# DLRM tower on one core: more tables looked up from on-chip copies, and tile 1's gram placed between tile 0's layers

## The edit

- Nine tables are looked up for all samples, and a tenth for tiles 2 and 3 (`LOOK_FROM`); 66 gathers remain instead of 78.
- A table's load is split into two DMAs, of 112 and of 13 partitions; three tables are held instead of five; high and low parts and one-hot matrices have two buffers each instead of three.
- `feats` holds all four tiles, and a look-up is copied from PSUM right into it; `early` and its copies are gone, and the turned dense feature stays in `dense_t`.
- A look-up multiplies all eight high chunks first and starts when half of the one-hot matrix is there; the low chunks follow.
- Layer 1, 2 and 3 write to three free banks, which look-ups and transposes share in a fixed order (`START`, `FILL`). The gram of tile 1 runs between the layers of tile 0 (`JOINED`).
- The gram's stationary operand is 123 columns wide instead of 128, and the draws read 27 partitions instead of 32.
- The weights of layers 1 and 2 are loaded after table 5 instead of after the last table, and an early ScalarE instruction brings in its function table.

```diff
-EARLY = 5
-LATE = 3
-LATE_FROM = 2
-LATE_AT = ((0, 1), (0, 3), (1, 1))
-RING = 3
-HOTS = 3
-LOADED = 5
+USED = (SPG - 1) * PAD + SLOTS
+LOOK_FROM = (0,) * 9 + (2,)
+LOOKUPS = len(LOOK_FROM)
+FIRST = LOOK_FROM.count(0)
+RING = 2
+HOTS = 2
+LOADED = 3
+FREE_BANKS = 3
+START = ((DENSE,), (LOOK, 0), (LOOK, 1), (TURN, 0, 0), (LOOK, 2), (TURN, 0, 1), (LOOK, 3), (TURN, 0, 2), (LOOK, 4),
+         (TURN, 0, 3), (TURN, 0, 4), (LOOK, 5), (LOOK, 6), (TURN, 1, 0), (LOOK, 7), (TURN, 1, 1), (LOOK, 8), (TURN, 1, 2))
+FILL = {(0, "gram"): ((TURN, 1, 3), (TURN, 1, 4)), (0, "l2"): ((TURN, 2, 0),),
+        (1, "pairs"): ((TURN, 2, 1),), (1, "l2"): ((TURN, 2, 2),), (1, "end"): ((LOOK, 9), (TURN, 2, 3)),
+        (2, "gram"): ((TURN, 3, 0),), (2, "l2"): ((TURN, 3, 1),), (2, "end"): ((TURN, 3, 2), (TURN, 3, 3))}
+JOINED = (0,)
...
-                sp.dma_start(look_ids_sb[:, i, :], look_ids[i].partition_broadcast(P)).then_inc(look_ids_loaded[i], 16)
-                if i == EARLY + 1:
-                    sp.wait_ge(gathered[F - 1], 16)
+                sp.dma_start(look_ids_sb[:, i, samples_of(i)], look_ids[i, samples_of(i)].partition_broadcast(P)
+                             ).then_inc(look_ids_loaded[i], 16)
                 if i >= LOADED:
                     sp.wait_ge(lo_made, i - LOADED + 1)
-                sp.dma_start(look_sb[:, i % LOADED, :, :].rearrange("p k d -> p (k d)"),
-                             tables[i].rearrange("(p k) d -> p (k d)", k=LC)).then_inc(look_loaded[i], 16)
+                table = tables[i].rearrange("(p k) d -> p (k d)", k=LC)
+                for a, b in ((0, WIDE), (WIDE, LP)):
+                    sp.dma_start(look_sb[a:b, i % LOADED, :, :].rearrange("p k d -> p (k d)"), table[a:b, :]
+                                 ).then_inc(look_loaded[i], 16)
...
             def look_up(i):
-                for k in range(LC):
-                    for part in (look_hi, look_lo):
+                claim(place(LOOK, i))
+                pe.wait_ge(hi_made, i + 1)
+                for part, made in ((look_hi, hi_made), (look_lo, lo_made)):
+                    if part is look_lo:
+                        pe.wait_ge(lo_made, i + 1)
+                    for k in range(LC):
+                        if part is look_hi and k == 0:
+                            pe.wait_ge(hot_made, 2 * i + 1)
+                        if part is look_hi and k == HALF:
+                            pe.wait_ge(hot_made, 2 * i + 2)
...
             for t in range(TILES):
+                if t - 1 not in JOINED:
+                    gram(t, range(UNITS))
+                fill(FILL.get((t, "gram"), ()))
+                layer1_dense(t)
+                if t in JOINED:
+                    gram(t + 1, range(0, 2))
+                turn_pairs(t)
+                fill(FILL.get((t, "pairs"), ()))
+                if t in JOINED:
+                    gram(t + 1, range(2, UNITS))
+                layer1_pairs(t)
+                fill(FILL.get((t, "l1"), ()))
+                layer2(t)
+                fill(FILL.get((t, "l2"), ()))
+                layer3(t)
+                fill(FILL.get((t, "end"), ()))
...
             def keep_look(i):
-                act.wait_ge(looked, i + 1)
-                nc.scalar.copy(early[:, 1 + i, look_samples(i)], look_bank(i)).then_inc(look_kept, 1)
-            def place_early(t):
-                nc.scalar.copy(feats[:, :, :, 0:n].rearrange("p q s f -> p s q f"),
-                               early[:, 0:n, t * P:(t + 1) * P].rearrange("p f (s q) -> p s q f", s=SPG)
-                               ).then_inc(early_placed, 1)
+                act.wait_ge(filled, place(LOOK, i) + 1)
+                first = LOOK_FROM[i]
+                nc.scalar.copy(feats[:, first:, :, :, 1 + i].rearrange("p t q s -> p t s q"),
+                               look_bank(i).rearrange("p (t s q) -> p t s q", t=TILES - first, s=SPG)
+                               ).then_inc(kept, 1)
```

More of the change, by code:

```diff
@@ L34 @@
 UNIT = 2 * GPB
+UNITS = GROUPS // UNIT
 SPAN = SLOTS // 2 + 1
@@ L37, with place, looked_slots @@
 PAIR_TILES = [(a, min(a + P, PAIRS)) for a in range(0, PAIRS, P)]
-EARLY = 5
-LATE = 3
-LATE_FROM = 2
-LATE_AT = ((0, 1), (0, 3), (1, 1))
-LOOKUPS = EARLY + LATE
-RING = 3
-HOTS = 3
-LOADED = 5
-AHEAD = ((1, 1, 1, 1, 2), (1, 1, 1, 1, 1), (1, 1, 1, 1, 1))
-WARM = 26
-BEHIND = 1
-GAP_CHUNKS = (4, 4)
+LOOK_FROM = (0,) * 9 + (2,)
[4 more added lines that the diff above has]
+LOADED = 3
+WARM = 26
+FREE_BANKS = 3
+DENSE, LOOK, TURN = "dense", "look", "turn"
+START = ((DENSE,), (LOOK, 0), (LOOK, 1), (TURN, 0, 0), (LOOK, 2), (TURN, 0, 1), (LOOK, 3), (TURN, 0, 2), (LOOK, 4),
[4 more added lines that the diff above has]
+JOINED = (0,)
+PLACES = START + tuple(what for at in sorted(FILL, key=lambda at: (at[0], ("gram", "pairs", "l1", "l2", "end").index(at[1])))
+                       for what in FILL[at])
+def place(*what):
+    return PLACES.index(what)
+def looked_slots(t):
+    return sum(first <= t for first in LOOK_FROM)
 def look_rows(vocabulary):
@@ L186, in dlrm_tower @@
         l2_done = sem("l2_done")
-        h2_kept = [sem(f"h2_kept_{m}") for m in range(C2)]
+        h2_kept = sem("h2_kept")
         l3_done = sem("l3_done")
@@ L190, in dlrm_tower, with free_bank, samples_of @@
         y_stored = sem("y_stored")
[L192 to L203, removed]
-        def look_bank(i):
[L207 to L217, removed]
+        def free_bank(n):
+            return n % FREE_BANKS if n < len(START) else FREE_BANKS - 1
+        def samples_of(i):
+            return slice(LOOK_FROM[i] * P, B)
+        def look_bank(i):
+            return free_ps[:, free_bank(place(LOOK, i)), 0:B - LOOK_FROM[i] * P]
         def draw_block(copy, u, s):
-            at = slice(s * PAD, (s + 1) * PAD)
+            at = slice(s * PAD, s * PAD + SLOTS)
             bank = (u % 2) * (UNIT // GPB)
@@ L280, in _ @@
                         if t >= 1:
[L282 removed]
+                            pool.wait_ge(gathered[f - FIRST], t * 16)
                         if t >= 2:
[L285 removed]
+                            pool.wait_ge(filled, place(TURN, t - 2, (f - looked_slots(t - 2)) // BATCH) + 1)
                         nc.gpsimd.indirect_dma_start(
[L287 removed]
+                            out=rows[:, t % 2, f - FIRST, :], out_offset=None, in_=tables[f],
@@ new lines, in look_up @@
+            def look_up(i):
+                claim(place(LOOK, i))
[8 more added lines that the diff above has]
+                            pe.wait_ge(hot_made, 2 * i + 2)
+                        if part is look_hi and k == LC - 1 and i < FIRST:
+                            pe.wait_ge(last_hot_made, i + 1)
@@ L313, in turn @@
             def turn(t, j):
-                if batches_before(t, j) >= 2:
-                    pe.wait_ge(kept, batches_before(t, j) - 1)
+                n = place(TURN, t, j)
+                claim(n)
                 for at, f in enumerate(BATCHES[t][j]):
-                    pe.wait_ge(gathered[f - EARLY], (t + 1) * 16)
-                    last = nc.tensor.transpose(turn_ps[:, turn_bank(t, j), at, :], rows[:, t % 2, f - EARLY, :],
-                                               ident[:])
@@ L322, in turn @@
[L322 to L329, removed]
+                    pe.wait_ge(gathered[f - FIRST], (t + 1) * 16)
+                    last = nc.tensor.transpose(free_ps[:, free_bank(n), at * P:(at + 1) * P],
+                                               rows[:, t % 2, f - FIRST, :], ident[:])
+                last.then_inc(filled, 1)
@@ new lines, in turn_dense, with fill @@
+            def turn_dense():
+                pe.wait_ge(dense_loaded, 16)
+                for t in range(TILES):
+                    last = nc.tensor.transpose(free_ps[:, free_bank(0), t * P:(t + 1) * P], dense_sb[:, t, :], ident[:])
+                last.then_inc(filled, 1)
+            def fill(steps):
+                for what in steps:
+                    if what[0] == LOOK:
+                        look_up(what[1])
+                    elif what[0] == TURN:
+                        turn(what[1], what[2])
@@ L331, in gram @@
+            def gram(t, units):
+                pe.wait_ge(kept, 1 + max(n for n, what in enumerate(PLACES) if what[:2] == (TURN, t)))
+                if LOOK_FROM.count(t):
+                    pe.wait_ge(kept, 1 + max(place(LOOK, i) for i in range(L) if LOOK_FROM[i] == t))
+                for u in units:
+                    if t * UNITS + u >= 2:
                         pe.wait_ge(drawn_dve, t * UNITS + u - 1)
@@ L335, in gram, with layer1_dense @@
                         at = i % GPB * SPG * SLOTS
-                        dst = gram_ps[:, (u % 2) * (UNIT // GPB) + i // GPB, at:at + SPG * SLOTS]
+                        dst = gram_ps[0:USED, (u % 2) * (UNIT // GPB) + i // GPB, at:at + SPG * SLOTS]
                         last = nc.tensor.matmul(dst.rearrange("p (s c) -> p s c", s=SPG),
```

(158 more changed lines are left out.)

130 lines of the change are left out of this document (61 added, 69 removed).

## The computation

```python
e = jnp.stack([tbl_0[ids[:, 0]], ..., tbl_25[ids[:, 25]]], axis=1)      # [512, 26, 128]
sd = jnp.einsum('bfd,bd->bf', e, dense)
ss = jnp.einsum('bfd,bgd->bfg', e, e)
iu, ju = jnp.triu_indices(26, k=1)
h = jnp.concatenate([dense, sd, ss[:, iu, ju], dense], axis=1)           # [512, 607]
h = jnp.maximum(h @ W_top1 + b_top1, 0.0)                                # W_top1 [607, 512]
h = jnp.maximum(h @ W_top2 + b_top2, 0.0)                                # W_top2 [512, 256]
y = h @ W_top3                                                           # W_top3 [256, 1]
```

## Where the time went without the edit

| what | value |
|---|---|
| time, median of 3 runs | 140.49 us (140.23 to 141.41) |
| span of the profiled execution, first to last instruction | 137.8 us |
| TensorE matmul busy | 109.1 us, 79% |
| VectorE busy | 68.0 us, 49% |
| ScalarE busy | 57.6 us, 42% |
| GpSimd busy (78 gathers) | 81.0 us, 59% |
| DMA moved | 13.52 MB, mean 98 GB/s |
| a cast to `look_hi`, a subtraction to `look_lo` | 1.05 us, 1.23 us |

### One profiled run, no edit

One profiled execution on the slowest core, in us unless ns is written; L12 is line 12 of the kernel. 1 busy time (PEld: TensorE's weight loads), 2 busy tenths in 40 slices (PEclk: granted clock), 3 DMA queues, 4 the chain that ended last, 5 costly groups with the idle time before them and its releaser, 6 DMA issues.

```text
span 137.8 us, 1924 instructions
## 1 busy us (share of the span) xinstructions
PE 109.1 (79%) x712; PEld 96.8 (70%) x712; DVE 68.0 (49%) x146; ACT 57.6 (42%) x90; POOL 81.0 (59%) x86
## 2 busy tenths in 40 slices
PE   5903897489958349669899999599999599994794
PEld 5802666367746239669889799499899498993792
DVE  1082929376490501736832149964145842368331
ACT  0073151619360871363481436537345853362001
POOL 3787877887777877787877787787777000000000
PEclk9985569977999755777999999999999999999689
DMA  3895547646468484442121222121122000000000
GB/s 53 186 236 177 193 157 219 204 160 182 151 204 246 148 249 148 159 138 62 40 59 40 57 57 61 39 57 56 39 62 57 19 5 0 0 0 0 0 5 1
DMA packets 7104, 13.52 MB, mean 98 GB/s; under 512 B 2191, under 2 KB 3215, under 8 KB 7095
## 3 DMA queue, kind: packets, MB, share of 16 engines
q1 hardware_dynamic: 4598, 8.28, 19.9%
q0 software_dynamic: 2496, 5.12, 13.9%
HBM read 13.39 MB, written 0.00 MB: 97 GB/s over the span
## 4 chain that ended last, share of the span: by engine, by line
PE 39%; DMA 20%; POOL 16%; DVE 12%; issue 7%; ACT 3%; SPq 0%; DVEq 0%
POOL rows L286 16%; PE gram_ps L337 14%; DMA look_sb<-tbl 14%; PE gram_ps L364 10%; DMA rows<-tbl,ids_sb 4%; DVE gram_sb L226 4%; PE look_ps L307 4%; PE pair_ps L376 3%; PE look_ps L376 3%; ACT gram_sb L226 2%; PE turn_ps L320 2%; DVE one_hot L432 2%; DVE look_lo L441 2%; DVE dots_pad L462 2%; DMA ids_sb<-ids 1%
## 5 line engine op out<-in xcount | busy, mean ns | idle before, releaser
L286 POOL DMA_INDIRECT rows<-tbl,ids_sb x78 | 80.2, 1028 | 25.1 <-issue 22.6
L337 PE MATMUL gram_ps<-feats 128*128 128x108 f32 x256 | 34.6, 302 | 4.6 <-ACT gram_sb L226 2.3
L337 PEld LDWEIGHTS gram_ps<-feats 128*128 128x128 f32 x256 | 33.7, 217 | 5.9 <-issue 4.7
L226 DVE COPY gram_sb<-gram_ps 32x216 f32<-32x216 f32 x32 | 16.6, 519 | 20.6 <-PE gram_ps L337 20.2
L432 DVE TENSOR_SCALAR one_hot<-look_ids_sb,row_of 125x512 fp32r<-125x512 int32 (+1 forms) x59 | 21.5, 434 | 5.6 <-DMA look_ids_sb<-look_ids 5.4
L226 ACT COPY gram_sb<-gram_ps 32x216 f32<-32x216 f32 x32 | 16.9, 528 | 16.8 <-PE gram_ps L337 16.6
L307 PE MATMUL look_ps<-one_hot,look_hi 125*128 125x512 f32 (+1 forms) x48 | 18.1, 397 | 4.3 <-ACT early L533 3.7
L513 ACT CAST look_hi<-look_sb 125x1024 fp32r<-125x1024 f32 x8 | 8.4, 1046 | 27.1 <-DMA look_sb<-tbl 27.1
L441 DVE TENSOR_TENSOR look_lo<-look_sb,look_hi 125x1024 fp32r<-125x1024 f32 x8 | 9.8, 1225 | 16.7 <-ACT look_hi L513 16.6
L307 PE MATMUL look_ps<-one_hot,look_lo 125*128 125x512 f32 (+1 forms) x48 | 17.4, 382 | 0.0
L307 PEld LDWEIGHTS look_ps<-one_hot,look_hi 125*128 125x128 f32 x48 | 10.5, 218 | 6.5 <-issue 5.1
(11 more groups left out here) (40 smaller groups left out, 80.7 us busy)
## 6 DMA issues: line engine op xcount, KB each, us to landing
look_sb<-tbl SPq DMA_DIRECT2D x8, 500.0 KB
look_ids_sb<-look_ids SPq DMA_DIRECT2D x8, 256.0 KB, 15.2
rows<-tbl,ids_sb POOLq DMA_INDIRECT x78, 5.3
wp_sb<-w_pairs SPq DMA_DIRECT2D x2, 256.0 KB
w_sb<-w SPq DMA_DIRECT2D x1, 512.0 KB
dense_sb<-dense SPq DMA_DIRECT2D x1, 256.0 KB, 10.5
wd_sb<-w_dense_a SPq DMA_DIRECT2D x1, 256.0 KB, 9.4
wd_sb<-w_dense_b SPq DMA_DIRECT2D x1, 256.0 KB, 17.1
```

Source lines behind the costliest of these rows:

```text
L226: return copy(dst, src)
L286: nc.gpsimd.indirect_dma_start(out=rows[:, t % 2, f - EARLY, :], out_offset=None, in_=tables[f], in_offset=bass.IndirectOffsetOnAxis(ap=id ...
L337: last = nc.tensor.matmul(dst.rearrange("p (s c) -> p s c", s=SPG), feats[:, q, :, :].rearrange("p s c -> p (s c)"), feats[:, q, :, 0:SLOT ...
```

## Measured

New time over old: 1.0254, so slower.

The changed kernel takes 146.0 us (median of 4 runs, 143.9 to 147.03) against 140.82 us of the kernel before on the same chip (4 runs). The ratio is 1.0254, 95% interval 1.0174 to 1.0334: slower by over 1%, with 2% inside the interval, where 131.5 us and a clear gain were forecast. The profiled execution took 144.99 us, with a span of 143.1 us.

The account below looks back on a forecast made before the run. Table loads were taken to bound the kernel until gram 0, then TensorE: 53.5 + 87.3 - 12.5 = 128.3 us of span, plus 2.7 outside it, 131 us; 131.5 us predicted for a slower start, range 126.5 to 138.

Parts of the forecast that it names:

- The sum, first stage: Start to gram 0: split loads even out the DMA engines, a table every 4.5 us, gram 0 at 53.5 us, 3 later.
- The step that failed: From gram 0 to the end of the span: 12.5 us come off the 87.3 us it took before.
- the second stage of 87.3 us: From gram 0's complete operand to the end of the span, taken as limited by TensorE; 12.5 us expected off.
- three half look-ups that become one: Look-ups after gram 0 starts: less TensorE work at 1.87 us per half look-up, 3.7 us saved.
- 1.3 for transposes: After gram 0 starts: two batches of tile 1's transposes move ahead and one goes, 1.3 us saved.
- gram 0 at full clock: Tile 0's gram: clock near full, where before it took some 14 us against 7.34, so 5 us saved.
- the weave: Tile 1's gram among tile 0's layers: hides one tile's draw, transpose and packing waits, 2.5 us saved.
- The named way to the other side: Table loads at the start: split no quicker, 6.2 us a table, gram 0 at 66 us, 143.5 us; slower given 0.12.

## Review

### Why the prediction was wrong

**The main cause of the outcome.** The change leaves part of the next tile's work for the end of a tile, where nothing else runs: the tenth table's one-hot matrix, low part and look-up and a batch of transposes after tile 1's layers (8.2 us between the last layer and gram 2, 0 before), and the last batches of transposes through one PSUM bank after tile 2's layers (4.2 us from layer 2 to gram 3, 0.84 before). The kernel before put such pieces singly between the gram, pairs and layers of a tile. With the one-hot matrix and low part made before tile 0, the look-up and transposes of both ends placed between the steps of tiles 1 and 2, and nothing else changed, the kernel took 133.5 us, 0.9406 of before (0.927 to 0.9541), where the change as it stands took 146.0 us, 1.0254 of before. From gram 0 on, that is 75.45 us instead of 88.6.

**The sum, first stage: right.** The forecast was a table every 4.5 us and gram 0 at 53.5 us, because a load of 125 partitions keeps only some of the DMA engines busy. Measured: tables 4.0 us apart, then one step of 8.9 us while the weights pass, gram 0 at 54.5 us. With a single load a table again, tables came 6.2 us apart, gram 0 at 75.4 us, and the kernel took 165.1 us. The Trainium skill, "DMA: Bandwidth & Descriptors", section "Why a DMA increments its semaphore by 16 and not by 1", says that a DMA runs on the largest number of engines up to 16 that divides the slowest dimension of both its sides. By that rule we estimate 5 engines for 125 partitions, 16 for 112 and 13 for 13. This case agrees as far as its views go, a DMA share of 0.54 with loads outstanding before and 1.06 after, though no view here tells the engines apart.

**The step that failed.** The prediction took 12.5 us off the second stage of 87.3 us: 3.7 for three half look-ups that become one, 1.3 for transposes, 5 for gram 0 at full clock, 2.5 for placing tile 1's gram between tile 0's layers (the weave). What failed is that the half look-up and the transposes that remain were priced at TensorE's time for them, 1.87 us and 0.44 us a batch, as if they still stood beside other work. The diff's table of fills (`FILL`) puts them at the ends of tiles, and there each piece costs its whole chain: VectorE's 3.3 us for the one-hot matrix and low part, TensorE's product, ScalarE's copy out of the bank (0.59 to 0.73 us), with TensorE idle while the others work. That made 8.2 us of what was priced at 2.3 (1.3 of them low clock, by the trace with a single load a table, where the same pause took 6.9 us). With the one-hot matrix and low part made early, alone, those 8.2 us became 4.7, and the kernel took 140.1 us, level with the 139.99 us of before on the same chip.

**The terms up to the end of tile 1's layers came true.** That stretch fell by 16.1 us, from 48.6 to 32.5, of which 2.3 are the look-up and transposes that merely moved behind it. Gram 0 and its draws took 14.5 us before (50.6 to 65.1) and 7.1 after, 7.4 us less where 5 were forecast, and only in part by the clock, the one reason given. In the kernel before, ScalarE waited for a late table's load before it drew the first products of gram 0 from PSUM, and TensorE waited for ScalarE:

```profile
57.46 1.04 ACT L513 CAST look_hi<-look_sb 125x1024 fp32r<-125x1024 f32 x1 [5.19 <-DMA look_sb<-tbl]
...
59.73 5.42 PE L337 MATMUL gram_ps<-feats 128*128 128x108 f32 x32 [2.34 <-ACT gram_sb L226]
```

With tile 1's gram put back behind tile 0's layers the stretch is 37.0 us, so the weave was worth 4.5 us by the traces and not 2.5, with 1.5 of it low clock.

**The clock added to the damage, by an amount that varies.** In the changed kernel's profile the granted clock was 0.72 during gram 2 (9.76 us) and 0.81 during gram 3 (8.78 us), a mix of the levels of 1.2 and 2.4 GHz, where the kernel before had 1.00 from gram 2 to gram 3 and took 7.34 us a gram. With idle transposes filling the same pauses both grams took 7.13 us, 4.3 us less together; in that run's own time nothing was resolved. The low clock does not follow such a pause every time: with a single load a table, gram 2 took 7.14 us behind a pause of 6.9 us that nothing filled, and with the packing copy's 28th column back, gram 3 took 7.14 us behind the same 4.2 us. So the pauses cost their own length in every profile that has them, and the 4.3 us are what low clock added in the profile of the changed kernel. The Trainium skill, "TensorE: Matmul & The Clock Gate", section "HAM oscillation — how this bites in real kernels", describes waits for transfers between short bursts of products, behind which every burst starts cold. Here the waits are for VectorE and ScalarE; grams 2 and 3 of the changed kernel agree with it, and the two grams of 7.14 us do not.

**A term the prediction did not have.** The packing copy of the dots went from 0.56 to 0.92 us as its columns went from 28 to 27. With the 28th column back the copy took 0.56 us and the kernel 142.5 us, 1.0126 of before (1.0032 to 1.022). Most of what the trace shows for that, 88.6 to 83.1 us from gram 0 on, is clock (layer 1 of tiles 2 and 3 and gram 3, 1.5 + 1.6 + 1.6 us), in one profile, and the copy is not shown to be why the clock held.

**The named way to the other side** was that the split load would be no quicker, with 143.5 us. The time came near it, but by luck and not for that cause: the split kept its pace, and the first stage grew by only 4.0 us with nine tables.

**What stays open.** How much of the time the clock took in most executions, as against the profiled ones: the runs of the changed kernel spread over 3.1 us. What sets off the low clock, since equal pauses were followed by either level. Layer 1 of tile 2 took 2.94 us before and 4.25 us in the kernel with the work spread, after a wait of 2.48 us for the pairs. The kernel with the work spread and the 28th column was not run.

### What to carry to other kernels

When a change moves work for the next stage, read where each piece stands in the order of all engines, and price it there by its whole chain (operand made, product, bank emptied): beside other work it costs TensorE its own time, at a seam between stages it costs the sum of all engines. Keep such pieces single and between the steps of the running stage, above all when they share one buffer. Price a pause on TensorE as a range, since the clock can stretch what follows: gram 2 took 9.76 us behind a pause of 8.2 us in one run here and 7.14 us behind one of 6.9 us in another.

### What the runs showed that was not expected

- A VectorE copy between on-chip buffers of 756 float32 elements a partition (28 x 27) took 0.56 us and one of 729 (27 x 27) 0.92 us, although it is smaller. The Trainium skill, "VectorE: DVE Perf Modes", section "Mode 2×_2P — use both read ports for one tensor", describes a mode of two results a cycle for such copies, and asks for an outermost dimension that is even, or odd and equal on both sides. The source here is 27 rows with gaps and the destination 729 elements in one run (28 and 756, both even, in the faster copy), which fits if the destination counts as one dimension; that was not tried apart.
- The clock's answer to a wait is not fixed by the length of that wait. With the 28th column back, a wait of 2.11 us before the pairs of tile 2 was followed by a layer 1 of 2.99 us and one of 2.53 us in tile 3 by 2.98 us; in the changed kernel 2.47 us was followed by 4.50 us, and in the kernel before 1.52 us in tile 3 by 4.47 us.
- Splitting off 13 of 125 partitions brought the casts of successive tables, 500 KB each, from 6.2 to 4.0 us apart, and was worth 19 us of the kernel (165.1 against 146.0 us, medians on two chips).
